# Key weights and four context tiles by chunk, and eight key and value units chunk by chunk

### What is the reference?

```python
def _layernorm(x): ...                    # per token
q = rms_norm((x_norm @ Wq.T).reshape(bsz, 128, 16, 128), q_norm_w)
kv_in = concatenate([ctx (1024 tokens), x_norm (512 tokens)], axis=1)
k = rms_norm((kv_in @ Wk.T).reshape(bsz, 1536, 4, 128), k_norm_w)
v = (kv_in @ Wv.T).reshape(bsz, 1536, 4, 128)
q, k = rope(q, draft_pos), rope(k, pos)
probs = softmax(q @ k * SCALE)            # 16 heads of q on 4 of k and v
x = x + (probs @ v) @ Wo.T
x = x + ffn(_layernorm(x))                # shared + 2 of 8 experts
```

### What does the change do?

The key weights and the first four context tiles are laid out together in one input, `first`, of four chunks of 512 KB (4 KB in each partition), and are loaded ahead of all else; positions and frequencies are issued by ScalarE instead of SyncE. Tile 4 instead of tile 3 is the core's own tile of x. The split of the first four tiles goes by chunk too, beside that of the weights. `first_keys` does four key units at once, in four banks, chunk by chunk in three passes; `first_values` does the same for four value units. Angles, sines and cosines are made in one part instead of three. All four engines have new lists of steps. The arithmetic is unchanged.

```diff
-OWN = 3
+FIRST = 4
+OWN = 4
 X_TILES = (OWN, KT - 3, KT - 2, KT - 1)
 C_TILES = tuple(i for i in range(KT) if i not in X_TILES)
 LAST = KT - 1
 SLOTS = 3
-SLOT = {i: i % SLOTS for i in range(KT)}
-PROJ = [
-    ("k", 0), ("k", 1), ("v", 0), ("v", 1), ("k", 2), ("k", 3), ("v", 2), ("v", 3), ("q", 0), ("v", 4), ("k", 4),
-    ("k", 5), ("v", 5), ("k", 6), ("k", 7), ("v", 6), ("q", 1), ("k", 8), ("v", 7), ("q", 2), ("v", 8), ("k", 9),
-    ("q", 3), ("k", 10), ("k", 11), ("v", 9), ("v", 10), ("v", 11),
+SLOT = {i: (i - FIRST) % SLOTS for i in range(FIRST, KT)}
+assert C_TILES[:FIRST] == tuple(range(FIRST))
+PROJ = [("k", i) for i in range(FIRST)] + [("v", i) for i in range(FIRST)] + [
+    ("k", 4), ("v", 4), ("q", 0), ("k", 5), ("v", 5), ("k", 6), ("k", 7), ("v", 6), ("q", 1), ("k", 8), ("v", 7),
+    ("q", 2), ("v", 8), ("k", 9), ("q", 3), ("k", 10), ("k", 11), ("v", 9), ("v", 10), ("v", 11),
...
-ANGLE_PARTS = (slice(0, 2), slice(2, 6), slice(6, KT))
+ANGLE_PARTS = (slice(0, KT),)
...
+        first_raw = kv_plain[:, :, FIRST * P:KEYS]
+        wk_raw, first_ctx = first_raw[:, :, 0:512], first_raw[:, :, 512:1024]
+        first_st = kv[:, :, 2 * KEYS + FIRST * P:3 * KEYS].rearrange("p c (j t k) -> p c j t k", j=2, t=FIRST)
+        assert KEYS - FIRST * P == 1024 and KVH == DC
+        first_tabs = [kv_plain[:, i // 2, KEYS + FIRST * P + i % 2 * 2 * HD:KEYS + FIRST * P + (i % 2 + 1) * 2 * HD]
+                      .rearrange("p (a d) -> p a d", a=2) for i in range(FIRST)]
...
+        ps_first_v, ps_own = [banks[:, j] for j in (2, 3, 6, 7)], ps_p[0]
...
+            n = PROJ.index((kind, i))
+            if n < FIRST:
+                return ps_p[n]
+            if n == len(PROJ) - 1:
+                return ps_p[-1]
+            return ps_first_v[n - FIRST] if n < 2 * FIRST else ps_p[(n - 1) % len(ps_p)]
...
-                load_c(0)
                 for c in range(DC):
-                    sp.dma_start(wraw[0][:, c], wk[:, c]).then_inc(wk_loaded[c], 16)
-                sp.dma_start(posi[:, :], pos).then_inc(const_loaded, 16)
-                sp.dma_start(invf[:, :], inv_freq).then_inc(const_loaded, 16)
-                load_c(1)
+                    sp.dma_start(first_raw[:, c], first[c]).then_inc(first_loaded[c], 16)
                 sp.dma_start(nw[:, :, 0, :], normw).then_inc(nw_loaded, 16)
                 for c in range(DC):
-                    sp.dma_start(wraw[1][:, c], wv[:, c]).then_inc(wv_loaded[c], 16)
-                sp.dma_start(xres[:, :], x[:, 0]).then_inc(x_loaded[0], 16)
+                    if c == 2:
+                        sp.dma_start(xres[:, :], x[:, 0]).then_inc(x_loaded[0], 16)
+                    sp.dma_start(wvraw[:, c], wv[:, c]).then_inc(wv_loaded[c], 16)
                 sp.dma_start(idt[:, :], ident).then_inc(idt_loaded, 16)
-                load_c(2)
+                load_c(4)
                 load_wq(0)
-                load_c(3)
+                load_c(5)
                 sp.dma_start(xring[:, 1], x[:, 1]).then_inc(x_loaded[1], 16)
                 load_wq(1)
                 sp.dma_start(gatew[:, :, :], gate).then_inc(small_loaded, 16)
                 sp.dma_start(ebias[:, :], expert_bias).then_inc(small_loaded, 16)
                 sp.dma_start(earlier[:, :, :], before).then_inc(small_loaded, 16)
-                load_c(4)
                 sp.wait_ge(x_turned, 1)
                 sp.dma_start(xring[:, 0], x[:, 2]).then_inc(x_loaded[2], 16)
-                load_c(5)
                 load_c(6)
+                load_c(7)
                 load_wq(2)
-                load_c(7)
                 sp.wait_ge(x_turned, 2)
                 sp.dma_start(xring[:, 1], x[:, 3]).then_inc(x_loaded[3], 16)
                 load_wq(3)
...
                 def first_keys():
-                    ps, weights = bank("k", 0), wkv[:, 0]
-                    high, low = st[:, SLOT[0], 0], st[:, SLOT[0], 1]
-                    pe.wait_ge(st_high, 1)
+                    weights = wkv[:, 0]
                     for c in range(DC):
+                        high, low = first_st[:, c, 0], first_st[:, c, 1]
+                        pe.wait_ge(first_high, c + 1)
                         pe.wait_ge(w_high, c + 1)
-                        pe.matmul(ps, high[:, c], weights[:, 0, c], start=(c == 0), stop=False)
-                    pe.wait_ge(st_low, 1)
-                    for c in range(DC):
-                        pe.matmul(ps, low[:, c], weights[:, 0, c], start=False, stop=False)
-                        pe.wait_ge(w_low, c + 1)
-                        mm = pe.matmul(ps, high[:, c], weights[:, 1, c], start=False, stop=(c == DC - 1))
-                    mm.then_inc(unit_mm, 1)
+                        for t in range(FIRST):
+                            pe.matmul(ps_p[t], high[:, t], weights[:, 0, c], start=(c == 0), stop=False)
+                        pe.wait_ge(first_low, c + 1)
+                        if c < DC - 1:
+                            for t in range(FIRST):
+                                pe.matmul(ps_p[t], low[:, t], weights[:, 0, c], start=False, stop=False)
+                            pe.wait_ge(w_low, c + 1)
+                            for t in range(FIRST):
+                                pe.matmul(ps_p[t], high[:, t], weights[:, 1, c], start=False, stop=False)
+                            continue
+                        for t in range(FIRST):
+                            pe.matmul(ps_p[t], low[:, t], weights[:, 0, c], start=False, stop=False)
+                            pe.wait_ge(w_low, c + 1)
+                            pe.matmul(ps_p[t], high[:, t], weights[:, 1, c], start=False, stop=True).then_inc(unit_mm, 1)
+                def first_values(c):
+                    weights = wkv[:, 1]
+                    high, low, last = first_st[:, c, 0], first_st[:, c, 1], c == DC - 1
+                    pe.wait_ge(w_high, DC + c + 1)
+                    pe.wait_ge(first_low, c + 1)
+                    for t in range(FIRST):
+                        pe.matmul(ps_first_v[t], high[:, t], weights[:, 0, c], start=(c == 0), stop=False)
+                    if not last:
+                        for t in range(FIRST):
+                            pe.matmul(ps_first_v[t], low[:, t], weights[:, 0, c], start=False, stop=False)
+                    pe.wait_ge(wv_low[c % 2], c // 2 + 1)
+                    for t in range(FIRST):
+                        if last:
+                            pe.matmul(ps_first_v[t], low[:, t], weights[:, 0, c], start=False, stop=False)
+                        mm = pe.matmul(ps_first_v[t], high[:, t], weights[:, 1, c], start=False, stop=last)
+                        if last:
+                            mm.then_inc(v_mm, 1)
...
-                    (project, "k", 1), (project, "v", 0), (project, "v", 1), (turn_x, 0), (project, "k", 2),
-                    (project, "k", 3), (project, "v", 2), (turn_x, 1), (turn, "k", 0), (turn, "k", 1),
-                    (project, "v", 3), (project, "q", 0), (project, "v", 4), (project, "k", 4), (project, "k", 5),
-                    (project, "v", 5), (project, "k", 6), (turn, "k", 2), (project, "k", 7), (turn, "k", 3),
-                    (turn, "q", 0), (project, "v", 6), (project, "q", 1), (project, "k", 8), (turn, "k", 4),
-                    (turn, "k", 5), (maxima, 0, 0), (project, "v", 7), (maxima, 0, 1), (project, "q", 2),
-                    (turn, "k", 6), (turn_x, 2), (maxima, 0, 2), (project, "v", 8), (maxima, 0, 3), (turn, "k", 7),
-                    (project, "k", 9), (maxima, 0, 4), (turn_x, 3), (turn, "q", 1), (turn, "k", 8),
-                    (project, "q", 3), (maxima, 0, 5), (project, "k", 10), (turn, "q", 2), (maxima, 0, 6),
-                    (project, "k", 11), (project, "v", 9), (turn, "k", 9), (maxima, 0, 7), (project, "v", 10, 0, 2),
-                    (turn, "q", 3), (project, "v", 10, 2, 4), (turn, "k", 10), (maxima, 0, 8),
-                    (project, "v", 11, 0, 2), (turn, "k", 11), (maxima, 0, 9), (scores, 0), (maxima, 0, 10),
-                    (maxima, 0, 11), (scores, 1), (scores, 2), (project, "v", 11, 2, 3),
+                    (first_values, 0), (first_values, 1), (first_values, 2), (turn_x, 0), (first_values, 3),
+                    (turn, "k", 0), (turn, "k", 1), (project, "k", 4), (project, "v", 4), (project, "q", 0),
+                    (turn, "k", 2), (project, "k", 5), (turn, "k", 3), (project, "v", 5), (project, "k", 6),
+                    (turn, "k", 4), (project, "k", 7), (project, "v", 6), (turn, "q", 0), (turn_x, 1),
+                    (project, "q", 1), (turn, "k", 5), (project, "k", 8), (maxima, 0, 0), (project, "v", 7),
+                    (maxima, 0, 1), (turn, "k", 6), (project, "q", 2), (maxima, 0, 2), (turn, "k", 7),
+                    (project, "v", 8), (turn, "q", 1), (turn_x, 2), (project, "k", 9), (maxima, 0, 3),
+                    (project, "q", 3), (maxima, 0, 4), (turn_x, 3), (turn, "k", 8), (project, "k", 10),
```

(162 more changed lines are left out.)

67 lines of the change are left out of this document (30 added, 37 removed).

### What did one profiled run look like?

The page is one execution under the profiler, slowest core; times in us unless marked ns, Lnnn a source line. Parts: engine busy times, 40 slices in busy tenths (PEclk is TensorE's granted clock), DMA queues, the critical chain, the costliest instruction groups (busy, mean ns, idle before and its releaser), DMA issues.

```text
span 234.1 us, 3529 instructions; the slowest of 8 cores (229.7 to 234.1 us)
## 1 busy us (share of the span) xinstructions
PE 223.8 (96%) x1016; PEld 167.1 (71%) x1016; DVE 175.4 (75%) x305; ACT 150.4 (64%) x428; POOL 148.3 (63%) x154
## 2 busy tenths in 40 slices
PE   7499989999999999999999999999999999999995
PEld 4276776888676858877878776777677767678663
DVE  1475899946959896898799899979994587383422
ACT  3555965686865867776765865594668968464440
POOL 1055979935976876662978799589658999410000
PEclk9889999999999999999999999999999999999999
DMA  6999610730050000000999999966999870000001
GB/s 97 314 150 352 217 45 5 222 90 0 3 169 11 0 3 0 0 0 20 279 278 263 152 161 169 180 188 81 162 153 206 194 123 7 0 0 3 0 1 45
DMA packets 6914, 25.41 MB, mean 109 GB/s; under 512 B 1392, under 2 KB 2032, under 8 KB 4976
## 3 DMA queue, kind: packets, MB, share of 16 engines
q1 hardware_dynamic: 5744, 16.54, 24.4%
q0 software_dynamic: 1152, 8.65, 23.6%
HBM read 33.58 MB, written 0.26 MB: 145 GB/s over the span
## 4 chain that ended last, share of the span: by engine, by line
PE 81%; DVE 6%; DMA 5%; SPq 3%; issue 2%; POOL 1%; ACT 1%; DVEq 0%; ACTq 0%; POOLq 0%
PE banks L507 7%; PE banks L511 7%; PE banks L514 7%; PE banks L498 6%; DMA xres<-in_x 5%; PE banks L574 5%; PE banks L646 4%; PE banks L682 4%; PE banks L630 4%; PE banks L647 4%; PE banks L603 4%; PE banks L599 4%; PE banks L601 4%; PE banks L785 4%; PE banks L545 3%
## 5 line engine op out<-in xcount | busy, mean ns | idle before, releaser
L1171 POOL TENSOR_TENSOR work<-work_plain,work 128x512 fp32r<-128x512 f32 x48 | 61.6, 1294 | 19.6 <-ACT work L990 13.5
L987 ACT ACTIVATE work_plain<-banks 128x512 f32<-128x512 f32 x48 | 28.9, 601 | 26.3 <-DVE banks L1395 23.6
L1322 DVE TENSOR_REDUCE mx<-banks 128x1 f32<-128x512 f32 (+1 forms) x48 | 31.7, 684 | 5.0 <-PE banks L574 5.0
L990 ACT ACTIVATE work<-banks 128x512 fp32r<-128x512 f32 x48 | 28.9, 603 | 0.0
L1104 POOL TENSOR_TENSOR work_plain<-work_plain 128x512 f32<-128x512 f32 x16 | 23.6, 1477 | 7.4 <-issue 5.1
L1388 DVE TENSOR_TENSOR banks<-banks,work_plain 128x512 f32<-128x512 f32 x39 | 27.0, 691 | 1.5 <-ACT work_plain L987 1.2
L507 PE MATMUL banks<-work 128*128 128x512 f32 x92 | 26.7, 407 | 0.5 <-ACT work L862 0.5
L511 PE MATMUL banks<-work 128*128 128x512 f32 x92 | 25.2, 390 | 0.0
L514 PE MATMUL banks<-work 128*128 128x512 f32 x92 | 25.1, 390 | 0.0
L1095 POOL TENSOR_TENSOR rr<-sse,mhalf 128x4 f32<-128x4 f32 x16 | 17.9, 1123 | 10.6 <-ACT sse L908 10.6
L905 ACT ACTIVATE work_plain<-banks 128x128 f32<-128x128 f32 x64 | 17.0, 291 | 11.8 <-PE banks L498 7.2
(11 more groups left out here) (167 smaller groups left out, 495.8 us busy)
## 6 DMA issues: line engine op xcount, KB each, us to landing
kv<-in_wexp POOLq DMA_DIRECT2D x5, 1088.0 KB, 17.2
work_plain<-in_wq SPq DMA_DIRECT2D x4, 1024.0 KB, 9.0
work_plain<-in_wo SPq DMA_DIRECT2D x4, 1024.0 KB, 11.9
q_plain<-in_ctxt SPq DMA_DIRECT2D x8, 256.0 KB, 3.1
work_plain<-in_sw SPq DMA_DIRECT2D x1, 1536.0 KB, 12.5
work<-in_wexp POOLq DMA_DIRECT2D x1, 1088.0 KB, 15.6
kv_plain<-in_wk SPq DMA_DIRECT2D x4, 256.0 KB, 7.2
kv_plain<-in_wv SPq DMA_DIRECT2D x4, 256.0 KB, 6.7
```

Of the source, the lines that this page charges most:

```text
L987: act.activation(p[:, s % RING], ps_s[s % RING], ACT.Exp, scale=SCALE).then_inc(p_done, 1)
L990: act.activation(ph[:, s % RING], ps_s[s % RING], ACT.Exp, scale=SCALE).then_inc(ph_done, 1)
L1171: pool.tensor_tensor(pl[:, s % RING], p[:, s % RING], ph[:, s % RING].bitcast(F32), ALU.subtract)\
L1322: dve.tensor_reduce(mx[:, g % 2, heads[0]:heads[1], c:c + 1].rearrange("p h a -> p (h a)"), ps_m[max_bank(j)][:, 0:count * n].rearrange("p ...
```

### How long did it take before?

| what | value |
|---|---|
| time, median of 3 runs | 235.7 us (235.18 to 236.46) |
| span of the profiled execution, slowest core | 234.1 us (cores: 229.7 to 234.1 us) |
| TensorE busy in the span | 223.8 us, 96% |
| VectorE, ScalarE, GpSimd busy | 175.4, 150.4, 148.3 us |
| chain that ended last | TensorE 81%, VectorE 6%, DMA 5% |

### What was expected?

TensorE was taken to bound the kernel from 33.55 us to the attention; about 7 us recoverable before that, less 1.3, about 1.5 and 0.7, left about 3.5 us: 232.2 us, between 229.3 and 235.2 us.

### Did it help?

Run time went up by 2.9%.

The kernel became slower: 242.9 us (median of five) against 235.7 us, a ratio of 1.029 with a 95% interval of 1.026 to 1.032. The spans of its cores are 238.0 to 241.0 us. In some executions (two of these five, and three of seven and seven of twelve in two of the experiments) some of the cores are slower by 15 us or more; every ratio here compares the other executions alone.

What follows compares the result with a forecast made beforehand.

Steps and rivals of the forecast that it cites:

- the forecast gain of 3.5 us: Before 33.55 us: about 7 us recoverable (2 + 5.2), less 1.3, about 1.5 and 0.7 us, leaves about 3.5 us.
- First key matmul at about 6.8 us, 2 us earlier: Kernel start: after two ScalarE copies of about 0.65 us, key matmuls start near 6.8 us, 2 us earlier.
- the forecast's 5.5 to 10.5 us: Kernel start: the four chunks are in at about 5.5, 7, 9 and 10.5 us; no later chunk comes too late.
- Angles move into VectorE's idle start: Kernel start: angles fill VectorE's idle time, relieving bunched normalising, for which 0.7 us is still taken off.
- 1.3 us taken off for a low clock: Kernel start: the clock may again be low, so 1.3 us is taken off the gain.
- 2.2 us taken off for waits in the value units and for bunched key units, with TensorE dense afterwards: Value units' weights, split between key units' squares: about 1.5 us off; bunched normalising: 0.7; dense TensorE carries gain to end.
- eight units did run without tiles of x: Start: eight units need no tile of x; part of recovering 5.2 us of chunk, clock and tile losses.
- The strongest way to the other side: Through the projections: VectorE and GpSimd lag TensorE, gaps lose about 9 us against 7 gained, 237.5 us; slower overall 0.12.

### Why was the prediction wrong?

232.2 us was forecast and 242.9 us measured. **The main cause of the slowdown is two small transfers.** Positions and frequencies, 38 KB, were moved to ScalarE's queue, where they run beside the 2 MB of the first chunks and land only at 7.6 to 10.1 us. VectorE's list has five angle steps, which need them, ahead of the low parts of the first chunk, which TensorE needs. So TensorE, after its first four key matmuls, stood still for 3.9 to 6.5 us. With these two transfers alone issued ahead of the chunks the kernel took 1.007 of the time before instead of 1.029, which gives back about 5.1 of the 7.2 us; issued behind them, 1.042. With VectorE's low parts put ahead of the angles, and the transfers left late, it took 1.020, because the sines on ScalarE then held up the value weights.

The trace of the changed kernel's slowest core accounts for the miss (its span is 241.0 us; the forecast gain of 3.5 us taken from the old span of 234.1 us gives 230.6):

- *First key matmul at about 6.8 us, 2 us earlier.* On this core it came at 8.58 us (5.45 to 8.87 us over the cores). The chunks landed later than the forecast's 5.5 to 10.5 us, at about 7.3, 9.8, 11.4 and 13.4 us. Miss: 1.8 us. In the kernel before, an early start had bought little: five cores that began their keys at 5.85 to 6.42 us reached the first score at 102.35 to 103.16 us, and the two that began at 8.88 and 9.20 us at 103.64 and 103.21 (the eighth, at 6.56 us, reached it at 99.29). On its slowest core the chain that ended last does not pass through the first key matmuls at all; it runs from the transfer of the first tile of x through its normalisation to the turn of a tile of x:

```profile
8.49 11.47 DMA xres<-in_x
...
33.55 0.66 PE banks L558 x4
```

- *Angles move into VectorE's idle start.* **This step failed.** The idle time was there, but it was idle for lack of the frequencies, and in the new list the angles block the splits. The forecast checked when the chunks arrive and never when the two small transfers would. Miss: 4.6 us. The Trainium skill, Perfetto Trace Analysis, "Tensor Engine Instruction (MATMUL, LD_WEIGHTS)", says that ScalarE, VectorE and GpSimd take their instructions strictly in order; the trace agrees, with a split whose input was ready at about 7.9 us and which began at 14.38 us.
- *1.3 us taken off for a low clock.* The 48 key matmuls took 19.2 us, of which 10.9 us are their work at four in 0.91 us and 4.6 us the wait; 3.7 us are left, most of it the sixteen matmuls that went at some 0.43 us, four ahead of the long wait and twelve behind it. During and after that wait another core shows granted clocks of 0.52 and 0.56. Miss: 2.4 us. Where the small transfers came first, and TensorE was also given filler work until the first chunk, the clock stayed at 1.00, the keys took 11.1 us on one core instead of 13.9 with the small transfers first alone, and the kernel came to 1.001 of before.
- *2.2 us taken off for waits in the value units and for bunched key units, with TensorE dense afterwards.* From the first value matmul to the first score it takes 83.4 us. The work in it is 19.5 units at 2.73 us, four query units at 3.43, twenty turns at 0.44 and eleven score maxima at 0.24, 78.4 us; so 5.0 us are lost. By the same prices the kernel before lost 0.6 of the 70.1 us from 33.55 us to its first score. TensorE's longest waits there, of the changed kernel, in its timeline:

```profile
40.55 0.63 PE L599 MATMUL banks<-idt,work_plain 128*128 128x128 f32 x4 [0.75 <-DVE work_plain L1332]
...
59.97 0.63 PE L599 MATMUL banks<-idt,work_plain 128*128 128x128 f32 x4 [0.62 <-DVE work_plain L1332]
...
89.05 3.70 PE L526 MATMUL banks<-work_plain,kv_plain 128*128 128x512 f32 x8 [0.64 <-DVE kv L1372]
...
93.21 0.47 PE L632 MATMUL banks<-kv,q 128*128 128x512 f32 x1 [0.46 <-DVE mx L1387]
```

  Each is a turn, a query unit or a maximum that waits for VectorE; with a fifth of 0.36 us such waits come to 2.8 us, and the rest is spread over shorter gaps. Miss: 2.8 us. Behind VectorE stands GpSimd. Between 30 and 40 us VectorE is busy for 4.95 us and GpSimd for 9.83 (9.90 and 8.49 before), and GpSimd's share of the chain that ended last went from 1 to 7%. Between the key units and the turn at 40.55 us this chain does not follow TensorE's value units but the normalising of the key units (first the timeline, then four pieces of the chain):

```profile
36.80 1.76 DVE L1332 TENSOR_TENSOR work_plain<-work_plain 128x512 f32<-128x512 f32 x1 [2.81 <-POOL work_plain L1165]
```

```profile
26.59 1.15 ACT work_plain L965 x8
...
35.52 1.25 POOL work_plain L1165
...
39.69 0.73 DVE work_plain L1332
...
40.55 0.63 PE banks L599 x4
```

  The 83.4 us did not change on any core when the start was moved by some 4 us either way, so the loss belongs to the new order of steps, not to the late transfers. No run changed those steps one at a time, so which of them costs it stays open.

The misses are 1.8, 4.6, 2.4 and 2.8 us, 11.6 together; the rest of the kernel gave back 0.6 us (129.9 instead of 130.5 us after the first score). That makes 11.0 us where 10.4 were missed, so the terms close to within 0.6 us. The mechanism of a gain was not wrong in kind: eight units did run without tiles of x. But it buys little even when its two costs are removed. With early positions and a steady clock, the cores took 94.4 to 95.5 us from their first key matmul to their first score; in the kernel before the slowest core took 94.8 us, and the eight 92.7 to 96.9 us. What eight units by chunk save at the start is lost again in the lists behind, where TensorE loses 5.0 us instead of 0.6, 2.8 of them in waits for VectorE.

The strongest way to the other side was named as bunched key units that keep VectorE and GpSimd behind TensorE for 9 us. The direction was the one that came, and such waits did appear, but they were not the main cause: they come to 5.0 us in all and use up the gain, and with the two small transfers first and the clock steady the kernel, with these waits still in it, took 1.001 of the time before.

### What carries over to other kernels?

When a change puts large transfers first, list the small ones that any early step needs, and look up where their consumer stands in its engine's list: here 38 KB issued beside 2 MB landed only at about 10.1 us on the slowest core, after the second of the four large chunks (about 9.8 us), and everything that stood behind the consumer in its engine's list waited with it. Idle time ahead of a step can only be filled by work whose input is there; check the input's landing time before booking the gain. When reordering removes waits, price the waits of the new order too, since the engine that was fed may only meet the next wait sooner.

### What was not expected of the hardware?

A transfer of 32 KB that ScalarE issued took 8.9 us beside the four chunks that SyncE issued, and 3.4 us when SyncE issued it ahead of them (6.4 to 8.9 and 3.0 to 3.6 us over the cores). The rows are the DMA issues of the first 25 us on the slowest core (KB each, us to landing) of the changed kernel, and then of the kernel with the two transfers first:

```profile
invf<-in_inv_freq ACTq DMA_DIRECT2D x1, 32.0 KB, 8.9
...
posi<-in_pos ACTq DMA_DIRECT2D x1, 6.0 KB, 5.9
```

```profile
invf<-in_inv_freq SPq DMA_DIRECT2D x1, 32.0 KB, 3.4
...
posi<-in_pos SPq DMA_DIRECT2D x1, 6.0 KB, 1.6
```

So a second queue gave no right of way. The Trainium skill, DMA: Bandwidth & Descriptors, "Queues, rings and completion order", says that the queues of two issuing engines share the same 16 DMA engines and that each of these takes turns between them by packets; the trace agrees in that the small transfer did not have to wait for the whole 2 MB (the last chunk landed near 13.4 us), but no run here separates the turns from other causes.

Behind the long wait TensorE's matmuls took 0.43 us each for some 5 us, which cost another 2.5 us beside the wait's 4.6 on the slowest core. On core 3 the four matmuls ahead of its wait of 6.49 us took 1.17 us and the four behind it 2.08, so there the slow pace came with the wait; on core 2 the four ahead of it had taken 2.05 us already, after 2.71 us without work. The Trainium skill, TensorE: Matmul & The Clock Gate, "Part 1: The HAM clock gate (the "warmup" mystery)", gives the two levels as 1.2 and 2.4 GHz, and the pace of 0.43 against 0.23 us is close to that ratio. The records of the clock can be silent: core 2 shows 1.00 throughout, and only the pace of its matmuls tells.
